# Half of each Toeplitz tile loaded from DRAM, the other half copied on chip

## The diff under test

The Toeplitz ring becomes three tiles of 128 rows with four channels in two columns of places. For each step one DMA loads 64 rows, 316 columns wide, of two channels into partitions 0 to 63, and another the same of the other two channels into partitions 64 to 127. ScalarE copies the first load, shifted by 64 columns, to partitions 64 to 127; GpSimd copies the second to partitions 0 to 63. A matmul then reads 126 rows as before. The reversing copies go from GpSimd to VectorE and their ring from three buffers to two. The projection weights are loaded in `first_norm` for the first pass, and halfway through the first pass's convolutions for the second. SyncE's loop over the passes is unrolled. GpSimd issues the stores of the results between its copies. `ident` lies elsewhere and is loaded a second time behind the convolutions.

```diff
-def convolutions(nc, k, d, fm, filt_dram, att_dram):
+def convolutions(nc, k, d, fm, w_proj, filt_dram, att_dram):
@@ -389,23 +394,27 @@
     ctx = ExitStack()
     with ctx:
-        RR = 3
-        w_proj = k.sb(ctx, "w_proj", [F, 2, 2 * WIDE])
+        RR = 2
+        TR = 3
+        SHIFT = 64
+        FROM = (0, L + SHIFT)
         x_buf = k.sb(ctx, "x_buf", [HALF, B + 8 * WIDE * B])
         x = x_buf[:, B:].rearrange("t (o h p n) -> t o h p n", o=2, h=2, p=2)
         x_blocks = x_buf[:, :].rearrange("t (k b) -> t k b", b=B)
-        toep = k.sb(ctx, "toep", [HALF, TR, 2, L])
+        toep = k.sb(ctx, "toep", [128, TR, 2, 2 * L + SHIFT])
         rev = k.sb(ctx, "rev", [F, RR, 2, HALF])
         p_p = [k.ps(ctx, f"p_p{r}") for r in range(4)]
         p_c = [k.ps(ctx, f"p_c{r}") for r in range(4)]
         BANKS = 2 * NQ
         NW = WIDE // QC
         STEPS = STAGES * NW
-        TILES = 2 * STEPS
         STORES = WIDE // CG
         w_in = k.sem("w_in")
-        toep_in = [k.sem(f"toep_in{r}") for r in range(TR)]
+        low_in = [k.sem(f"low_in{r}") for r in range(TR)]
+        high_in = [k.sem(f"high_in{r}") for r in range(TR)]
+        raised = k.sem("raised")
+        lowered = k.sem("lowered")
         zeros_set = k.sem("zeros_set")
         rev_ready = k.sem("rev_ready")
         first_used = k.sem("first_used")
@@ -428,18 +437,23 @@
         @block.sync
         def _(sp):
-            with sp.Fori(0, PASSES) as g:
-                sp.wait_ge(proj_copied, g * BANKS + 4)
-                sp.dma_start(w_proj[:, :, :], d["w_proj"][:, bass.ds(g, 1), :, :].rearrange("f g o n -> f (g o) n")).then_inc(w_in, 16)
-                for m in range(TILES):
-                    s, c = m // (2 * NW), (m % (2 * NW)) * 2
+            for g in range(PASSES):
+                for m in range(STEPS):
+                    s, c = m // NW, (m % NW) * QC
                     kind, first = ((0, 1), (1, 0), (0, 1))[s]
-                    at = filt_dram.ap().rearrange("r s c t -> (r s c t)")[
-                        bass.ds(g * (WIDE * PAD) + ((kind * STAGES + s) * F + c) * PAD + first, 1)]
-                    src = bass.AP(at.tensor, at.offset, [[1, HALF], [PAD, 2], [1, L]])
-                    sp.wait_ge(conv_done, g * TILES + m + 1)
-                    sp.dma_start(toep[:, m % TR, :, :], src).then_inc(toep_in[m % TR], 16)
+                    if g + 1 < PASSES and m == STEPS // 2:
+                        sp.wait_ge(proj_copied, (g + 1) * BANKS + 4)
+                        sp.dma_start(w_proj[:, :, :], d["w_proj"][:, g + 1, :, :]).then_inc(w_in, 16)
+                    def rows(c):
+                        at = filt_dram.ap().rearrange("r s c t -> (r s c t)")[
+                            bass.ds(g * (WIDE * PAD) + ((kind * STAGES + s) * F + c) * PAD + first, 1)]
+                        return bass.AP(at.tensor, at.offset, [[1, SHIFT], [PAD, 2], [1, L + SHIFT]])
+                    sp.wait_ge(conv_done, g * STEPS + m + 1)
+                    sp.dma_start(toep[0:SHIFT, m % TR, :, 0:L + SHIFT], rows(c)).then_inc(low_in[m % TR], 16)
+                    sp.dma_start(toep[SHIFT:128, m % TR, :, L:2 * L + SHIFT], rows(c + 2)).then_inc(high_in[m % TR], 16)
+            sp.wait_ge(w_in, 16 * PASSES)
         @block.tensor
         def _(pe):
@@ -464,18 +478,17 @@
                     pe.wait_ge(prod_done, g * STEPS + n + 1)
                     for t in range(2):
-                        r = 2 * n + t
-                        pe.wait_ge(toep_in[r % TR], g * (16 * TILES // TR) + 16 * (r // TR) + 16)
+                        pe.wait_ge((raised, lowered)[t], g * STEPS + n + 1)
                         for c in range(2):
                             ch = q * QC + 2 * t + c
-                            tt = toep[:, r % TR, c, :]
+                            tt = toep[0:HALF, n % TR, c, FROM[t]:FROM[t] + L]
                             near, far = (tt[:, HALF:L], tt[:, 0:HALF]) if s % 2 else (tt[:, 0:HALF], tt[:, HALF:L])
                             to = p_c[n % 4][0:HALF, (2 * t + c) * 2 * B:(2 * t + c + 1) * 2 * B]
                             y0 = 1 + (o * 4 + p) * WIDE + ch
                             pe.matmul(to, near, x[:, o, :, p, ch * B:(ch + 1) * B], start=True, stop=False)
                             m = pe.matmul(to, far, x_blocks[:, 0:y0 + 1:y0, :], start=False, stop=True)
-                        m.then_inc(conv_done, 1)
+                    m.then_inc(conv_done, 1)
         @block.scalar
         def _(act):
@@ -490,24 +503,23 @@
                     dst = x[:, o, :, :, :].rearrange("t h p (c b) -> t h (p c) b", b=B)[:, :, :, 2 * q:2 * q + 2]
                     src = p_p[n % 4][0:HALF, :].rearrange("t (b h k) -> t h k b", b=2, h=2)
                     act.activation(dst, src, ACT.Copy).then_inc(proj_copied, 1)
+                for m in range(STEPS):
+                    act.wait_ge(low_in[m % TR], g * (16 * STEPS // TR) + 16 * (m // TR) + 16)
+                    act.activation(toep[SHIFT:128, m % TR, :, 0:L], toep[0:SHIFT, m % TR, :, SHIFT:SHIFT + L], ACT.Copy).then_inc(raised, 1)
         @block.gpsimd
         def _(pool):
             pool.sem_inc(att_stored, 1)
             with pool.Fori(0, PASSES) as g:
-                for r in range(2 * NQ):
-                    if r < RR:
-                        pool.wait_ge(proj_done, g * BANKS + NQ // 2)
-                    elif (r - RR) % 2:
-                        pool.wait_ge(proj_done, g * BANKS + NQ + (r - RR) // 2 + 1)
-                    else:
-                        pool.wait_ge(first_used, g * NQ + (r - RR) // 2 + 1)
+                for m in range(STEPS):
+                    pool.wait_ge(high_in[m % TR], g * (16 * STEPS // TR) + 16 * (m // TR) + 16)
                     apart(pool)
-                    pool.tensor_copy(rev[:, r % RR, :, :], fm[:, r * 2 * HALF:(r + 1) * 2 * HALF].rearrange("f (j t) -> f j t", j=2)[:, :, ::-1]).then_inc(rev_ready, 1)
-                for v in range(STORES):
-                    pool.wait_ge(prod_done, g * STEPS + STEPS - (STORES - 1 - v) * (CG // QC) + 4)
-                    pool.dma_start(att_dram[bass.ds(g * STORES + v, 1), :, :, :].rearrange("o t h n -> (o t) h n"),
-                                   x[:, 0, :, 0, v * CG * B:(v + 1) * CG * B]).then_inc(att_out[v], 16)
+                    pool.tensor_copy(toep[0:SHIFT, m % TR, :, FROM[1]:FROM[1] + L], toep[SHIFT:128, m % TR, :, L:2 * L]).then_inc(lowered, 1)
+                    for v in range(STORES):
+                        if m == min(STEPS - (STORES - 1 - v) * (CG // QC) + TR, STEPS) - 1:
+                            pool.wait_ge(prod_done, g * STEPS + STEPS - (STORES - 1 - v) * (CG // QC) + 4)
+                            pool.dma_start(att_dram[bass.ds(g * STORES + v, 1), :, :, :].rearrange("o t h n -> (o t) h n"),
+                                           x[:, 0, :, 0, v * CG * B:(v + 1) * CG * B]).then_inc(att_out[v], 16)
                 for v in range(STORES):
                     pool.wait_ge(att_out[v], g * 16 + 16)
                     pool.sem_inc(att_stored, 1)
@@ -517,11 +529,21 @@
             dve.memset(x_buf[:, 0:B], 0.0).then_inc(zeros_set, 1)
             dve.sem_inc(conv_done, TR)
             dve.sem_inc(prod_done, 4)
+            dve.sem_inc(w_in, 16)
             with dve.Fori(0, PASSES) as g:
+                for r in range(2 * NQ):
+                    if r < RR:
+                        dve.wait_ge(proj_done, g * BANKS + NQ // 2)
+                    elif (r - RR) % 2:
+                        dve.wait_ge(proj_done, g * BANKS + NQ + (r - RR) // 2 + 1)
+                    else:
+                        dve.wait_ge(first_used, g * NQ + (r - RR) // 2 + 1)
+                    apart(dve)
+                    dve.tensor_copy(rev[:, r % RR, :, :], fm[:, r * 2 * HALF:(r + 1) * 2 * HALF].rearrange("f (j t) -> f j t", j=2)[:, :, ::-1]).then_inc(rev_ready, 1)
                 for n in range(STEPS):
                     s, q = n // NW, n % NW
                     o, p = place(s + 1)
-                    dve.wait_ge(conv_done, g * TILES + 2 * n + 2 + TR)
+                    dve.wait_ge(conv_done, g * STEPS + n + 1 + TR)
                     nxt = x[:, o, :, p, q * QC * B:(q + 1) * QC * B]
                     y = p_c[n % 4][0:HALF, :].rearrange("t (c h b) -> t h c b", c=QC, h=2)
                     if s < STAGES - 1:
```

More of the change, by code:

```diff
@@ L58 @@
 NK += NK % 2
-TR = 6
 WIDE = 64
@@ L260, in _, with first_norm @@
             ch.link(dve.tensor_tensor(bn[:, 1:2], small[:, 1:2], rs[:, 2:3], ALU.subtract))
-def first_norm(nc, k, d, ident, bn, fm, h0_dram):
+def first_norm(nc, k, d, ident, bn, fm, w_proj, h0_dram):
     ctx = ExitStack()
@@ L280, in first_norm @@
         hn_ready = k.sem("hn_ready")
+        w_in = k.sem("w_in_b")
         h_done = k.sem("h_done")
@@ L294, in _ @@
         def _(sp):
+            sp.dma_start(w_proj[:, :, :], d["w_proj"][:, 0, :, :]).then_inc(w_in, 16)
             with sp.Fori(0, NQ // U) as i:
@@ L300, in _ @@
```

(16 more changed lines are left out.)

## What the kernel has to compute

```python
x = einsum('btw,wvs->btvs', X, W_proj)   # X: 64 x 252 x 128, s = 0..3
f = einsum('tw,wvs->tvs', pe, W_filt)    # one filter of 252 taps per channel and stage
y = x[..., 0]
for i in range(3):
    y = causal_conv(y, f[..., i]) * x[..., i + 1]   # by FFT, padded to 504
```

## Baseline

| | |
|---|---|
| median time | 1784.95 us |
| profiled execution, its own time | 1787.49 us |
| span of the profile | 1785.8 us |
| TensorE busy | 1554.3 us (87%) |
| VectorE, ScalarE, GpSimd busy | 909.9, 766.4, 720.6 us |
| DMA moved | 171.98 MB, 96 GB/s mean |
| first and last convolution matmul | 206.9 and 480.5 us |

### Profiler output for the unedited kernel

One profiled execution on the slowest core, in us unless ns is written; L12 is line 12 of the kernel. 1 busy time (PEld: TensorE's weight loads), 2 busy tenths in 40 slices (PEclk: granted clock), 3 DMA queues, 4 the chain that ended last, 5 costly groups with the idle time before them and its releaser, 6 DMA issues. The chain is left out here.

```text
span 1785.8 us, 43098 instructions
## 1 busy us (share of the span) xinstructions
PE 1554.3 (87%) x13365; PEld 1244.8 (70%) x13366; DVE 909.9 (51%) x2816; ACT 766.4 (43%) x1490; POOL 720.6 (40%) x1082
## 2 busy tenths in 40 slices
PE   8678998999647649999999969999999982999999
PEld 5468988998646627887778745556555551999998
DVE  3781134023358853555555547777777773333333
ACT  7665400620055423333333226667666751444443
POOL 0351500230044367766666521655555565111111
PEclk9757999999865569999999989999999995999999
DMA  6331298259786621111111020111111112333333
GB/s 163 110 104 50 76 238 250 85 136 238 234 240 194 184 75 52 53 46 47 46 45 46 9 113 25 38 38 45 41 41 35 46 39 73 98 103 102 101 103 95
DMA packets 178262, 171.98 MB, mean 96 GB/s; under 512 B 34522, under 2 KB 164300, under 8 KB 176616
## 3 DMA queue, kind: packets, MB, share of 16 engines
q1 hardware_dynamic: 162584, 136.96, 26.9%
q0 software_dynamic: 15552, 33.33, 6.2%
HBM read 117.28 MB, written 52.93 MB: 95 GB/s over the span
## 5 line engine op out<-in xcount | busy, mean ns | idle before, releaser
L895 POOL DMA_INDIRECT xs_f<-xn_dram,rows x240 | 228.3, 951 | 113.7 <-issue 67.5
L1821 ACT ACTIVATE hid_i<-p_ui,b1e 128x256 f32<-128x256 f32 x280 | 117.6, 471 | 177.2 <-PE p_ui L1774 175.5
L1559 DVE TENSOR_TENSOR probs_g<-p_sc,decay 126x1008 f32<-126x1008 f32 x128 | 153.7, 1201 | 63.3 <-PE p_sc L1326 62.2
L476 PE MATMUL p_c<-x_buf,toep 126*126 126x128 f32 x768 | 159.6, 290 | 21.9 <-DMA toep<-filt_dram 19.3
L1515 POOL DMA_INDIRECT xs_dram<-xs,idx x128 | 128.9, 1007 | 84.6 <-DVE idx L1627 45.0
L529 DVE TENSOR_TENSOR x_buf<-p_c,x_buf 126x512 f32<-126x512 f32 x64 | 44.3, 692 | 214.8 <-PE p_c L477 214.8
L477 PE MATMUL p_c<-x_buf,toep 126*126 126x128 f32 x768 | 149.9, 277 | 0.0
L492 ACT ACTIVATE x_buf<-p_p 126x512 f32<-126x512 f32 x128 | 79.0, 617 | 153.1 <-PE p_p L455 153.1
L1020 ACT ACTIVATE hid<-p,b 128x512 f32<-128x512 f32 x128 | 88.0, 687 | 127.3 <-PE p L951 126.3
L476 PEld LDWEIGHTS p_c<-x_buf,toep 126*126 126x126 f32 x768 | 117.3, 193 | 32.2 <-issue 22.2
L1785 PE MATMUL p_yi<-w,hid_i 128*128 x1120 | 138.3, 277 | 0.5
(11 more groups left out here) (233 smaller groups left out, 3048.9 us busy)
## 6 DMA issues: line engine op xcount, KB each, us to landing
toep<-filt_dram SPq DMA_DIRECT2D x192, 248.1 KB
xs_i<-xs_dram SPq DMA_DIRECT2D x70, 128.0 KB, 2.0
h_i<-h_dram SPq DMA_DIRECT2D x70, 128.0 KB, 2.0
out<-res SPq DMA_DIRECT2D x70, 128.0 KB, 1.7
h_dram<-ht SPq DMA_DIRECT2D x32, 252.0 KB
att_dram<-x_buf POOLq DMA_DIRECT2D x4, 2016.0 KB, 11.3
h<-h_dram SPq DMA_DIRECT2D x16, 504.0 KB
att<-att_dram SPq DMA_DIRECT2D x64, 126.0 KB
```

What stands on the lines that cost most here:

```text
L476: pe.matmul(to, near, x[:, o, :, p, ch * B:(ch + 1) * B], start=True, stop=False)
L895: pool.indirect_dma_start(xs[:, c % 2, b, :], None, xn_dram[:, :], bass.IndirectOffsetOnAxis(ap=rows[:, p, b * EP + c:b * EP + c + 1], axi ...
L1559: dve.tensor_tensor(probs[:, n % 2, :, :].rearrange("t (r p) x -> t r (p x)", p=2), p_s[0:HALF, :, 0:2 * HALF], decay[:, :, :].rearrange(" ...
L1821: m = act.activation(hid[:, u, c, :], p_u[u][c // 2][:, c % 2 * RB:(c % 2 + 1) * RB], ACT.Relu, bias=b1e[:, u, c:c + 1])
```

## A guess before measuring

The prediction took Toeplitz loads to set the convolutions' pace, TensorE close behind, then a three-slot chain after the change. It summed 20 + 3 - 12 = 11 us won, giving 1774 us, range 1757 to 1790 us.

## Timing with the edit

New time over old: 1.0118, so slower.

The kernel became slower: 1805.91 us median (four runs, 1802.45 to 1810.62) against 1784.88 us in the same comparison, a ratio of 1.0118 with a 95% interval of 1.0094 to 1.0142. The profiled execution took 1804.39 us with a span of 1802.6 us, 16.8 us more than the span before.

What follows compares the result with a forecast made beforehand.

Steps and rivals of the forecast that it cites:

- 20 us won in the convolutions: Convolutions: steps go from 2.2 us to 1.95 or 2.0, winning about 20 us over 96 steps.
- The reversing stalls: Reversing copies: two buffers turn in 1.08 us where two pairs need 0.90; sixty-four turns cost about 11 us.
- the hand-overs: Reversing copies: passing a pair of tiles between engines was taken as 0.1 us of the 1.08 us turn.
- bandwidth stops binding: Convolutions: a step's load falls from 496 KB to 316 KB, so DMA bandwidth no longer sets the pace.
- the 5.6 us estimated: Convolutions: chain to refill one of three Toeplitz slots takes 5.6 us per three steps, 1.87 us per step.
- "Issue" read as instruction fetch: Convolutions: 22.2 us of "issue" waits read as late instruction fetch behind the busy DMA queues.
- The early projection weights: Projections: loading weights early removes a 2.0 us wait once, perhaps twice; 3 us won.
- The 1 us put down for the first ScalarE copy: After each pass's projections: the first ScalarE copy costs 1 us more, counted within the 12 us of losses.
- The other side: Slot chain takes 6.8 us under contention, steps stay at 2.25 us, reversing stalls make it 1800 us; slower given 0.18.

## Afterwards

### Why the prediction was wrong

**The main cause of the measured outcome.** The prediction gave 1774 us, 11 less than before; the kernel took 1805.91 us, 21 more. It is slower because the ring of reversed tiles shrank from three buffers of two tiles to two. TensorE then needs 1.21 us per reversed bank (four matmuls) instead of 0.90, 64 times. That part alone, put into the kernel before, took 1808.83 us against 1786.37; the same move to VectorE with three buffers kept took 1784.89. And the changed kernel with the same reversing space cut into four buffers of one tile took 1790.50. The forecast was a gain all the same because it also counted 20 us won in the convolutions, which did not come.

**The reversing stalls: mechanism right, size too small.** The prediction had two buffers turn in 1.08 us where a bank needs 0.90, and put the cost at 11 us. The trace shows 1.22 us and 18.7 us in the two projection stretches. The term that was mis-sized is the hand-overs, taken as 0.1 us. A bank starts at 182.32 us, its first pair is out at about 182.94 (0.45 us of matmuls and 0.17 until the last is out), the copy starts at 183.13 and takes 0.29, and TensorE goes on at 183.54: 0.19 and 0.12 us, 0.31 in all (the first includes a no-op that the code puts ahead of each copy). VectorE's copy was shorter than the nearly 0.39 us assumed, and the hand-overs ate that and more. Three buffers turn in about 1.22 us too, but cover three pairs, 1.34 us of matmuls, and so hide it.

**The 20 us won in the convolutions: this step failed.** The prediction said that with 36% fewer bytes "bandwidth stops binding" and that steps would go from 2.2 us to 1.95 or 2.0. As far as the DMA share tells, bandwidth did stop binding: the share fell from 0.92 to 0.57. But the first 44 steps of a pass took 2.08 and 2.07 us before and 2.05 and 2.04 after, some 3 us won in all, which is no more than traces of one and the same convolutions differ by (2.12 and 2.10 us with the reversing space in four small buffers). The last four steps of each pass, which run while 2 MB of results are stored, lost 4 (15.08 to 17.52 us, and 14.69 to 16.34). Two numbers were wrong. The 2.2 us of before was an average that held the stall at the store: those four steps took 15.08 and 14.69 us where four others take 8.3, so some 13 of the 20 us were this stall, and it stayed. Behind it TensorE also ran slower: after 6.4 us of waiting in the kernel after, the granted clock was 0.50 from 312.5 to 317.0 us, the lower of its two levels (1.2 of 2.4 GHz), and pairs of records came 0.43 us apart instead of 0.22; in the kernel before the same followed 5.2 us of waiting, with a granted clock of 0.50 from 304.0 to 308.5 us. And the new chain is longer than the 5.6 us estimated. One turn of a slot in the timeline of the kernel after, 237 to 244 us:

```profile
237.27 0.57 SPq L454 DMA_DIRECT2D toep<-filt_dram  x1
...
237.88 0.61 SPq L455 DMA_DIRECT2D toep<-filt_dram  x1
...
240.60 0.62 ACT L508 ACTIVATE toep<-toep 64x504 f32<-64x504 f32 x1 [1.99 <-DMA toep<-filt_dram]
...
241.26 0.60 POOL L517 COPY toep<-toep 64x504 f32<-64x504 f32 x1 [2.01 <-DMA toep<-filt_dram]
...
241.37 0.46 PE L489 MATMUL p_c<-x_buf,toep 126*126 126x128 f32 x2 [0.42 <-ACT toep L508]
...
243.39 0.57 SPq L454 DMA_DIRECT2D toep<-filt_dram  x1
```

The load is issued at 237.27 us, ScalarE's copy begins 3.33 us later and takes 0.62, TensorE starts at 241.37 and the slot is free at 243.39, when its next load is issued: 6.12 us for three steps, 2.04 us per step. TensorE needs 1.76 when nothing waits. Issue and landing were taken as 2.6 us together, by 128 KB loads that landed in 2.0; they took 3.3. That this chain sets the pace was shown, not only read: with each half of a slot released as soon as its own matmuls were done, at the same bytes, steps fell to 1.9 us and the kernel to 1793.35 us.

The Trainium skill, "DMA: Bandwidth & Descriptors", section "Anatomy of one DMA", gives a DMA that GpSimd issues a fixed cost of about 2.0 us beside its bytes. An estimate by that page's fit for 158 KB is 2.4 us; the loads here, which SyncE issued, took 3.0 us at the least, so for them the measurement decides.

**"Issue" read as instruction fetch: wrong.** The prediction took 22.2 us of "issue" for fetch behind busy DMA queues. With the queues far less busy the row stood at 25.7 us. It is the wait for the tile, seen a second time from the weight loads. The longest stall shows both names for one gap, before (timeline, 303 to 304 us):

```profile
303.49 0.50 PEld L476 LDWEIGHTS p_c<-x_buf,toep 126*126 126x126 f32 x2 [5.40 <-issue]
303.52 0.76 PE L476 MATMUL p_c<-x_buf,toep 126*126 126x128 f32 x2 [5.24 <-DMA toep<-filt_dram]
```

and after (timeline, 312 to 324 us):

```profile
312.44 0.50 PEld L489 LDWEIGHTS p_c<-x_buf,toep 126*126 126x126 f32 x2 [6.53 <-issue]
312.47 0.77 PE L489 MATMUL p_c<-x_buf,toep 126*126 126x128 f32 x2 [6.37 <-ACT toep L508]
```

In the timeline of the kernel before, at least 12 of the 22 "issue" waits, 18.2 of the 22.2 us, end within 0.04 us of a matmul's wait for a Toeplitz tile. So the rows of 22.2 and 19.3 us, which the prediction set side by side as two causes, were largely one loss.

**The early projection weights: about right.** 3 us were expected, from a 2.0 us wait that would go once or twice. The wait before the first pass's projections went from 3.6 us for the weights to 1.5 us for a signal of VectorE, so 2.1 us were won. The first projection matmul came 3.6 us earlier, but that start moves from trace to trace: 143.1 to 145.6 us in three kernels with the weights loaded late. The 2.0 us wait at the second pass, the row that the prediction read the term from, stayed at 2.1 us with the weights loaded half a pass ahead, so the size came out partly by luck. What this wait is for was not tried. The 1 us put down for the first ScalarE copy behind each pass's projections held: the first convolution matmul of each pass waits 1.43 us for it, where it waited 0.90 us for the last projection copy before, so 0.5 us more per pass.

**The other side.** The prediction's way to a slower kernel, 1800 us, had the right stalls of the reversing copies in it, and convolution steps that win nothing. Its reason for the latter was a slot chain of 6.8 us, stretched by contention in the landing and in GpSimd's copy. The runs showed the slot chain, at 6.1 us: the landing was longer, but GpSimd's copy took 0.60 us, and that contention lengthened the landing was not shown. This way was given too little weight: with hand-overs of 0.3 us and a landing of 3.3 us both its parts follow.

### What to carry to other kernels

A ring of buffers that is just long enough shows no wait in the profile, and it has hardly any slack (here three buffers covered 1.34 us with a turn of 1.22): add up its turn (use, hand-over, refill, hand-over) before taking a buffer away, and put 0.3 us for two hand-overs between engines, as measured here, not 0.1. Cutting a ring's space into more, smaller buffers can give back what the missing buffer took. When fewer bytes are to speed up a stage, work out what the chain of one slot allows at the new depth: here it was 2.04 us per step against 2.08 before at a DMA share of 0.92, so 36% fewer bytes bought next to nothing until the slots were released earlier. And take a stall that the change leaves alone, here the store's, out of the average before reckoning a gain per step.

### What the runs showed of the hardware

- The loads got smaller and fewer in rows (128 rows of 1,264 bytes, against 252 of 1,008), yet the issuing instruction on SyncE mostly took 0.57 to 0.61 us instead of 0.32. Why was not tried.
- A load of 158 KB into 64 partitions took 3.0 us at the least and 3.3 in the median from issue to landing; in the steady steps the DMA share was 0.57.
- VectorE's reversed copy took 292 ns for 252 columns and 228 ns for 126, so 0.51 ns per column and some 164 ns besides; GpSimd needed 397 ns for the 252. The Trainium skill, "VectorE: DVE Perf Modes", section "The perf-mode tier table", gives a float32 copy within SBUF twice the basic rate, 1227 ns for 2,048 columns; an estimate by the two durations here, 164 + 2,048 x 0.51, is 1.2 us, so the trace agrees, for a copy that runs backwards too.
- Halving the copies' width to 126 columns raised VectorE's busy time in the reversed banks (from 18.11 of 38.00 us to 23.62 of 27.00), and still made them faster.
